# Reordering four places of a linear attention and expert kernel: statistics, a store, router arithmetic, expert weight loads

### What is the reference?

```python
x = L0_attn_hidden_states                      # (4, 512, 512)
xn = layernorm(x)
# attention: 32 heads, 8 key/value groups, D = 128, chunks of 128 tokens
q, k, v = rope(xn @ Wq.T), rope(xn @ Wk.T), xn @ Wv.T
g = softplus(xn @ Win.T + dt_bias) * -exp(A_log_bias);  G = cumsum(g per chunk)
y_intra = (q k^T * decay) @ (v * dt)            # inside a chunk
cstates = k_dec^T (v * dt)                     # one state per chunk
state_c = state_(c-1) * exp(G_last) + cstates  # scan over 4 chunks
y = y_intra + (q * exp(G)) @ state
y = y / rms(y) * gnorm_w * silu(xn @ Wg.T)
att = y @ Wo.T
# feed forward: 16 experts in 4 groups, 2 picked for each token, one shared
scores = softmax(xn @ router_w + router_b) + router_bias
y = sum over the 2 picked experts: gate * (silu(xn w1 + b1) * (xn w2 + b2) @ w3 + b3)
z = silu(xn sw1 + sb1) * (xn sw2 + sb2) @ sw3 + sb3
return x + att + y + z
```

### Which lines change?

Five orders of instructions change; no operation is added or taken away. In the flush TensorE does both up products of the shared expert's second part before the matmuls that spread the scales. In the second half's first step SyncE issues the weight pieces 2 and 3 before the hold and the store of the sums. In both halves' first steps VectorE does the state update before the router's (or the decays') arithmetic. The up weights of experts 4 to 11 are loaded right after the shared up products, where they were loaded one by one behind the down weights and biases. At the start the statistics of the token tiles are computed one pair earlier in VectorE's order, and ScalarE's square roots go with them.

```diff
@@ -558,11 +558,11 @@
                                 hold(sp, done, count)
                         gload(0)
                         gload(1)
+                        att_piece(2, row(wg, kv, 2))
+                        att_piece(3, row(wg, kv, 3))
                         if first and half == 1:
                             hold(sp, u_add, 8)
                             sp.dma_start(part.rearrange("t p n -> p t n"), acc[:]).then_inc(part_out, 16)
-                        att_piece(2, row(wg, kv, 2))
-                        att_piece(3, row(wg, kv, 3))
                         gload(2)
                         if first and half == 0:
                             store_coefs()
@@ -660,10 +660,13 @@
             for e in range(2):
                 load_bias(bdram[e], e, e)
             hold(sp, u_up, u_count(1, 3))
+            for e in range(4, E - 4):
+                hold(sp, m12_in[e % 4], m12_from + 16 * (e // 4))
+                load_up(e)
             for e in range(2, E):
                 load_down(wm[e], e, e % 2)
                 load_bias(bdram[e], e, e % 4)
-                if e + 2 < E:
+                if E - 4 <= e + 2 < E:
                     if e + 2 == E - 4:
                         hold(sp, u_down, 2 * NT)
                     load_up(e + 2)
@@ -929,8 +932,8 @@
             normalise(0)
             normalise(1)
             for t in range(NTA):
-                if t in (0, 1, 2, 4, 6):
-                    deviation((1, 2, 3, 3, 4, 4, 5)[t])
+                if t in (0, 1, 2, 3, 5):
+                    deviation((1, 2, 3, 4, 4, 5)[t])
                 if t + 2 < NTA:
                     normalise(t + 2)
                 high_parts(t)
@@ -1510,10 +1513,10 @@
                 sum_squares(at)
                 shared_up(half, 0, (1,))
                 pe.wait_ge(wsplit_lo, shared_base(half) + 4 + 2)
-                spread_scales(at)
                 at.wait("rsln", 1)
                 at.before("stt", 3)
                 shared_up(half, 1)
+                spread_scales(at)

             def shared_down(half, blk, tiles=range(NCH)):
                 pe.wait_ge(u_lo, u_count(half, 2 * blk + 1))
@@ -1714,16 +1717,19 @@
             scales(1)
             dve.wait_ge(wl_hi, 1)
             v.tensor_tensor(wll, wlraw, plain(wlh), ALU.subtract).then_inc(wl_lo, 1)
+            stats(4)
+            link(stats(5))
+            aggregate(2)
             for t in range(NTA):
                 low_parts(t)
-                if t < 6:
-                    stats(2 * t + 4)
-                    ins = stats(2 * t + 5)
-                    if t in (0, 1, 3, 5):
+                if t < 5:
+                    stats(2 * t + 6)
+                    ins = stats(2 * t + 7)
+                    if t in (0, 2, 4):
                         link(ins)
-                        aggregate((2, 3, 4, 4, 5, 5)[t])
-                if t in (1, 2, 4, 6):
-                    scales((1, 2, 3, 3, 4, 4, 5)[t])
+                        aggregate((3, 3, 4, 4, 5)[t])
+                if t in (0, 1, 3, 5):
+                    scales((2, 3, 3, 4, 4, 5)[t])
                 if t == 8:
                     dve.wait_ge(br_hi, 1)
                     v.tensor_tensor(brl, brraw, plain(brh), ALU.subtract).then_inc(br_lo, 1)
@@ -1863,10 +1869,6 @@
                                     dve.wait_ge(x1_in, 16)
                                 if not first:
                                     late_acc(at, c, 1 - b)
-                                elif half == 0 and c == 0:
-                                    decays_e(1)
-                                elif half == 1 and c < 2:
-                                    (route_bases, route_gates)[c]()
                             if c < 3:

                                 at.wait("cstate", c + 1)
@@ -1880,6 +1882,10 @@
                                         ins = v.scalar_tensor_tensor(states[c][:, hs], states[c - 1][:, hs],
                                                                      head(3, c, h), CS[:, hs], ALU.mult, ALU.add)
                                     ins.then_inc(S["stt"], 1)
+                            if first and half == 0 and c == 0:
+                                decays_e(1)
+                            elif first and half == 1 and c < 2:
+                                (route_bases, route_gates)[c]()
                             if c:
                                 if c == 3:
                                     gate_rows(0)
```

### Where does the old version spend its time?

One profiled execution on the slowest core, in us unless ns is written; L12 is line 12 of the kernel. 1 busy time (PEld: TensorE's weight loads), 2 busy tenths in 40 slices (PEclk: granted clock), 3 DMA queues, 4 the chain that ended last, 5 costly groups with the idle time before them and its releaser, 6 DMA issues.

```text
span 2096.3 us, 32088 instructions
## 1 busy us (share of the span) xinstructions
PE 1980.6 (94%) x9216; PEld 1504.0 (72%) x9216; DVE 1616.7 (77%) x2937; ACT 1135.6 (54%) x2379; POOL 872.9 (42%) x705
## 2 busy tenths in 40 slices
PE   5799999999999999989899999999999999998992
PEld 3577777777777777767677777777777777677881
DVE  5877777777777777767977777777777777748995
ACT  5455555555555555542455555555555555537881
POOL 1243443434343434343354444444444444434661
PEclk9999999999999999999999999999999999999996
DMA  7222121212121212135121212121212121228778
GB/s 254 100 58 59 48 61 49 60 46 64 42 68 38 71 37 71 39 93 187 42 71 41 70 36 70 40 69 36 70 40 70 40 70 40 77 70 295 229 231 321
DMA packets 147515, 182.05 MB, mean 87 GB/s; under 512 B 12935, under 2 KB 89319, under 8 KB 147454
## 3 DMA queue, kind: packets, MB, share of 16 engines
q1 hardware_dynamic: 137310, 155.52, 25.5%
q0 software_dynamic: 8704, 25.21, 3.4%
q10 hardware_dynamic: 1440, 0.58, 0.1%
HBM read 152.90 MB, written 28.37 MB: 86 GB/s over the span
## 4 chain that ended last, share of the span: by engine, by line
PE 86%; DVE 5%; DMA 2%; issue 2%; ACT 2%; POOL 1%; SPq 0%; ACTq 0%; DVEq 0%; POOLq 0%
PE PJ L1228 14%; PE PJ L1230 14%; PE PJ L1229 14%; PE OU L1228 5%; PE OU L1229 5%; PE OU L1230 5%; PE SC L1363 5%; PE CS L1373 4%; PE YE L1384 4%; PE YI L1228 2%; PE YI L1229 2%; PE YI L1230 2%; PE TR L1311 1%; PE OU L1325 1%; PE TR L1228 1%
## 5 line engine op out<-in xcount | busy, mean ns | idle before, releaser
L471 POOL TENSOR_TENSOR zl<-yb,zh 128x512 fp32r<-128x512 f32 x122 | 157.8, 1294 | 309.9 <-ACT zh L977 309.9
L757 POOL TENSOR_TENSOR gm<-gbc,amask 128x512 f32<-128x512 f32 x128 | 180.7, 1412 | 202.4 <-DVE wfl L1859 175.8
L1228 PE MATMUL OU<-woh,zh 128*128 128x512 f32 x488 | 227.1, 465 | 2.0 <-POOL zl L471 2.0
L1228 PE MATMUL PJ<-xnh,wgh 128*128 128x512 f32 x512 | 221.3, 432 | 3.6 <-POOL wgl L727 3.6
L1228 PE MATMUL PJ<-xnh,wqh 128*128 128x512 f32 x544 | 219.7, 404 | 3.0 <-DVE qh_f L1778 1.8
L1230 PE MATMUL PJ<-xnh,wql 128*128 128x512 f32 x544 | 212.7, 391 | 0.0
L1229 PE MATMUL PJ<-xnl,wqh 128*128 128x512 f32 x544 | 212.7, 391 | 0.0
L1789 DVE SCALAR_TENSOR_TENSOR gm<-SC,hcoef,gm 128x128 f32<-128x128 f32 x512 | 144.2, 344 | 78.1 <-PE SC L1363 74.4
L1230 PE MATMUL PJ<-xnh,wgl 128*128 128x512 f32 x512 | 203.1, 397 | 0.0
L1229 PE MATMUL PJ<-xnl,wgh 128*128 128x512 f32 x512 | 202.8, 396 | 0.0
L977 ACT ACTIVATE zh<-yb 128x512 fp32r<-128x512 f32 x122 | 76.6, 628 | 230.0 <-PE OU L1230 161.2
(11 more groups left out here) (553 smaller groups left out, 5357.9 us busy)
## 6 DMA issues: line engine op xcount, KB each, us to landing
gbc<-decay_exponents SPq DMA_DIRECT2D x128, 256.0 KB, 4.8
stage<-in_wq SPq DMA_DIRECT2D x72, 256.0 KB, 3.4
stage<-in_wg SPq DMA_DIRECT2D x64, 256.0 KB, 2.6
stage<-in_wo SPq DMA_DIRECT2D x64, 256.0 KB, 2.6
gbc<-in_wm SPq DMA_DIRECT2D x48, 256.0 KB
stage<-in_wkv SPq DMA_DIRECT2D x34, 256.0 KB, 2.6
experts<-in_wm SPq DMA_DIRECT2D x16, 512.0 KB, 6.3
experts<-expert_rows SPq DMA_DIRECT2D x16, 512.0 KB, 14.5
```

Source lines behind the costliest of these rows:

```text
L471: nc.gpsimd.tensor_tensor(lo[:], yb[:, c, :], hi[:].bitcast(F32), ALU.subtract).then_inc(S["zlo"], 1)
L757: g.tensor_tensor(gm[:, c % 2, :].rearrange("p (h i) -> p h i", h=HG), gbc[:, c % 2, :].rearrange("p (h i) -> p h i", h=HG), amask[:].unsq ...
L1228: nc.tensor.matmul(out_, a_hi, b_hi, start=first, stop=False)
```

### What were the times without the change?

| what | value |
|---|---|
| median of 3 runs | 2097.31 us (2096.49 to 2097.52) |
| profiled execution | 2098.08 us, span 2096.3 us |
| PE (TensorE) busy | 1980.6 us, 94% of the span |
| DVE (VectorE) busy | 1616.7 us, 77% |
| ACT (ScalarE) busy | 1135.6 us, 54% |
| POOL (GpSimd) busy | 872.9 us, 42% |
| share of PE in the chain that ended last | 86% |
| PE busy between 10 and 36 us | 14.39 us of 26 |
| granted clock 36 to 62 us / 62 to 90 us | 0.89 / 0.82 |
| granted clock 915 to 935 us / 990 to 1012 us | 0.83 / 0.84 |

### What was expected?

TensorE, busy 94% of the span, was taken to bound the kernel; 2 + 4.6 + 0.5 + 2.4 + 4 = 13.5 us, cut to 10.5 us for returning waits, gave 2086.8 us, expected within 2081.5 to 2094 us.

### Did it help?

New time over old: 0.9958, so close to no change.

The changed kernel took 2090.7 us (median of 6 runs, 2088.77 to 2094.38), the kernel before 2099.05 us (median of 6, 2096.49 to 2102.56). The ratio is 0.9958, 95% interval 0.9945 to 0.9972, so the change takes off about 8.8 us (5.9 to 11.5) of 2099.

The account below looks back on a forecast made before the run.

Parts of the forecast that it names:

- What bounds the kernel: TensorE, busy 94% of the span; only its short idle stretches outside the loops can be won.
- The experts, 4 us forecast: Among the experts: 4 us won of 5.5 us of TensorE's waits for biases and low parts, with eight up weights early.
- 3.6 + 1 for the weight piece: Second half's first step: 3.6 us wait for a gate weight piece goes, about 1 us more from matmuls at lower clock.
- 0.5 for the router: Second half's first step: 3.2 us wait for the state goes, but router's arithmetic delays weighing and gate; 0.5 us won.
- The flushes, 2.4 us forecast: Both flushes: the product goes before the spreading, opening a chain of about 2.8 us; 1.2 us won, twice.
- somewhat more where the clock doesn't fall: In each flush: net 0.7 us at full clock, raised to 1.2 us where the clock doesn't fall.
- The start, 2 us forecast: At the start: 2 us won of VectorE's 8.0 us waiting for ScalarE's high parts, with statistics one pair ahead.
- The discount of 3 us: Whole kernel: some of the 13.5 us sum comes back as waits for the next thing, so 10.5 us forecast.

### Why was the prediction right as a whole and wrong in two of its parts?

The forecast was 2086.8 us, 10.5 us less, and the time came to 2090.7 us, 8.8 us less by the ratio. The main cause of the measured outcome is that two queue orders of SyncE no longer make TensorE wait. Loading the up weights of experts 4 to 11 at once made the kernel 6.3 us faster by itself (3.4 to 9.2), and putting two weight pieces ahead of the 2 MB store made it 2.5 us faster by itself (0.2 to 5.0). These two with the state update ahead of the router's arithmetic, and nothing else of the change, gave 11.5 us (7.6 to 15.3), no less than the whole change. The forecast is right in its time and its range, but part of that is luck: it took off 3 us for another reason than the one that held, which was that 2.4 us for the flushes and 2 us for the start did not arrive.

- **What bounds the kernel: right.** Only idle time of TensorE outside the loops was to be had; its busy time stayed (1980.6 and 1981.2 us).
- **The experts, 4 us forecast: right.** The 48 slots took 168.5 us before and 164.0 us changed; in all four traces with early loads it was 163.5 to 165.2 us, in all six without them 168.1 to 170.1 us. The cause was as stated: small bias loads and the up weights shared one order. Without the early loads the bias loads of 4 KB on the chain of waits landed 3.9 to 6.5 us after their issue beside the up weights, and 2.4 to 3.4 us after it once the up weights were in; in the first 16 slots TensorE waited 2.7 to 6.8 us for biases without the early loads and 1.5 to 2.2 us with them.
- **The second half's first step, 3.6 + 1 for the weight piece and 0.5 for the router: right in the sum, not in its parts.** The step fell from 52.5 to 47.5 us, and to 48.1 and 48.4 us in the two other kernels with both moves. With the pieces ahead of the store alone it fell by 3.8 us, and not in the way forecast. Not foreseen was the next wait: TensorE, earlier now, waits 2.4 us for VectorE, whose last query rotation stands behind the router's counts, so that only 2.5 us were won by the first scores. Nor was it foreseen that the wait for the state would then fall by itself, from 3.2 to 2.0 us. That the arithmetic, once behind the state, holds up what comes next was foreseen and is so: with the state ahead of the router's arithmetic alone, 2.1 us of the 3.2 us came back as other waits. The 0.5 us for this move is right beside the other one (0.5 to 1.1 us from the first scores to the end of the step); alone it won about 2.4 us of that stretch, which its whole step, 0.3 us shorter, hides behind a longer wait ahead of it.
- **The flushes, 2.4 us forecast: wrong.** The step that failed is "somewhat more where the clock doesn't fall": 0.7 us at full clock was raised to 1.2 us for each flush. One wait of 5.5 us became two, 2.2 us ahead of the up products and 2.9 us ahead of the out projection, only 0.5 us less together. And the clock did fall: in the changed kernel behind the second wait, where 14 matmuls followed each other at 0.43 us instead of 0.23, 2.8 us; in the two other kernels with this order behind both waits, 8 or 9 matmuls each. The old order ran 6 to 11 such matmuls slow, and the 8 of the spreading, which cost 0.5 us, so the new order saved nothing of this. With the new order alone the kernel was 2.9 us slower (0 to 5.9), the first flush about 1 us longer than in five of the seven traces with the old order, the second 1.2 us longer than their mean.
- **The start, 2 us forecast: the mechanism right, and nothing of it arrived.** The first sum of squares began at 118.2 us, in the six kernels with the old start at 116.4 to 118.9 us. The early statistics are worth more than the 2 us: alone they made the kernel 5.0 us faster (2.9 to 7.3), and VectorE's waits of 8.0 us for ScalarE's high parts fell to 5.0 us, in the changed kernel as well. The step that failed is one that the sum left out: it had nothing for the decays' arithmetic of the first half, which the change puts behind the state update. SyncE's stores of the coefficients and decays wait for it, and the load for the last chunk's mask stands behind them in the same order; in the changed kernel this load, 5.3 us, is on the chain of waits, and with the arithmetic in its old place it isn't. With that arithmetic put back into its old place in the changed kernel, TensorE's wait for the low part of the last chunk fell from 2.47 to 1.72 us, no matmul behind it ran at the low clock, and the first sum of squares began at 115.4 us instead of 118.2. That the whole kernel gains by putting it back (12.0 us against 8.8 us over the kernel before) is within the intervals' overlap and so not settled.
- **The discount of 3 us** for waits that come back: near in size by luck. 8.8 of 13.5 us arrived, but the second half's first step and the experts gave 9.5 us between the two traces, 9.1 us forecast, and lost nothing on balance. What is missing are the flushes' 2.4 us, gone by the low clock, and the start's 2 us, gone by a store and a load.

What stays open: why the statistics alone did so well at first. In that trace the first sum began at 111.1 us, with the statistics in the two other kernels at 115.4 and 118.2 us. Of the 4.3 us to the kernel with the decays in their old place, 1.6 us lie ahead of the first sums of the decays, 1.7 us between these and the second, and 1.1 us behind. The 1.7 us go with which of VectorE's instructions fall beside GpSimd's (below); it isn't settled how often they fall so well. Open too is why the new order of the flushes alone made the kernel slower as a whole: of the 5.9 us between its trace and that of the kernel before only 1.7 us lie in the flushes.

### What carries over to other kernels?

Where one engine issues all DMAs in program order, look for a large transfer, or a hold, in front of a small one that the busy engine needs next: here two such moves gave 6.3 and 2.5 us alone, as much as the whole change. Before moving arithmetic behind a critical update, look also for a store or load that waits for it on another engine. Splitting one long wait of TensorE into two shorter ones won nothing here, since the clock fell behind the shorter ones too (2.1 and 2.9 us). A wait that is taken away is worth only the distance to the next engine in line: with the 3.6 us wait for the weight piece gone, the first scores came 2.5 us earlier.

### What did the runs show of the hardware?

Some of VectorE's elementwise instructions take three to four times as long when one of GpSimd runs beside them. This is the timeline of the changed kernel's VectorE while the second decays are made; GpSimd was busy from 78.80 to 81.46 us and again until 82.87 us:

```profile
79.00 1.35 DVE L1685 TENSOR_TENSOR yb<-yb,gate 128x256 f32<-128x256 f32 x1
80.38 1.37 DVE L1687 TENSOR_TENSOR gate<-gate,yb 128x256 f32<-128x256 f32 x1
81.78 1.37 DVE L1688 TENSOR_TENSOR gate<-gate,yb 128x256 f32<-128x256 f32 x1
83.19 0.42 DVE L1689 SCALAR_TENSOR_TENSOR rs<-gate 128x256 f32<-128x256 f32 x1
```

With the statistics alone the same three took 0.42 us each, and only two others were slow: a `TENSOR_TENSOR` of 1.36 us (0.43 us in the changed kernel) and a `TENSOR_SCALAR` of 1.24 us (0.29 us there), which has one input. The second decays were ready 2.0 us sooner after the first (24.15 and 26.12 us). The Trainium skill, "SBUF — State Buffer", section "SBUF: two separate sides", says that a VectorE instruction with two SBUF inputs and a GpSimd one that reads SBUF take a port pair in turns, each for its whole length; the 1.37 us of the instructions above, all with two inputs, beside GpSimd instructions of 1.3 us agree.

The clock doesn't follow from one idle time alone. A wait of 2.47 us in the first step was followed by low clock and one of 2.2 us, in the kernel with the decays moved alone, was not; behind the same wait of 5.5 us, with the same order, 14 matmuls ran low in one trace and 19 in another. A wait of 2.0 us ahead of an out projection, early in the second half, was followed by 7 matmuls at 0.43 us in the kernel before and by none with the up weights early alone. So an idle time of two to three microseconds cost nothing in some traces and up to 2.8 us in others, and two traces of the same code can differ by that much.
